# An attention block on one core: the programs of four engines written out, in place of loops

## The edit

`walk` loses its two loops: a Python loop runs over the 4 batches and 8 blocks while the program is built, so VectorE, ScalarE, GpSimd and SP get 32 written-out blocks in place of 18, with constant waits and addresses. With batch and block known as numbers, `c` (the place of the block in its batch, or its parity in a loop) becomes the block's own number. TensorE's program stays.

```diff
-        def walk(eng, enter, block, leave, last_apart=False):
-            def batch(b):
+        def walk(enter, block, leave):
+            for b in range(B):
                 enter(b)
-                for n in range(3):
+                for n in range(NB):
                     block(b, n, n)
-                with eng.Fori(0, (NB - 4) // 2) as i:
-                    block(b, i * 2 + 3, 3)
-                    block(b, i * 2 + 4, 4)
-                block(b, NB - 1, NB - 1)
                 leave(b)
-            batch(0)
-            if last_apart:
-                with eng.Fori(1, B - 1) as b:
-                    batch(b)
-                batch(B - 1)
-            else:
-                with eng.Fori(1, B) as b:
-                    batch(b)
...
-            walk(sp, enter, blk, leave, last_apart=True)
+            walk(enter, blk, leave)
...
-            walk(pool, enter, blk, leave, last_apart=True)
+            walk(enter, blk, leave)
...
-            walk(act, enter, blk, leave, last_apart=True)
+            walk(enter, blk, leave)
...
-            walk(dve, enter, blk, leave, last_apart=True)
+            walk(enter, blk, leave)
```

## What the kernel has to compute

```python
def att(x, q_w, q_b, k_w, k_b, v_w, v_b, gamma):
    B, C, H, W = x.shape
    N = H * W
    q = conv1x1(x, q_w, q_b).reshape(B, -1, N)
    k = conv1x1(x, k_w, k_b).reshape(B, -1, N)
    v = conv1x1(x, v_w, v_b).reshape(B, C, N)
    energy = jnp.einsum('bdi,bdj->bij', q, k)
    attn = jax.nn.softmax(energy, axis=-1)
    out = jnp.einsum('bcj,bij->bci', v, attn).reshape(B, C, H, W)
    return gamma * out + x

def forward(x, ...):
    out = bilinear_resize(x, H // 2, W // 2)
    out = jax.nn.relu(bn(conv1x1(out, conv1_w), bn1_s, bn1_b))
    out = att(out, q_w, q_b, k_w, k_b, v_w, v_b, att_gamma)
    out = jax.nn.relu(bn(out, bn2_s, bn2_b))
    out = bn(conv1x1(out, conv2_w), bn3_s, bn3_b)
    out = bilinear_resize(out, H, W)
    return jax.nn.relu(out + x)
```

## Baseline

| | |
|---|---|
| median of 3 runs | 2550.02 us (2547.13 to 2552.75) |
| profiled execution | 2549.65 us, span 2547.8 us |
| busy: TensorE matmul / VectorE / ScalarE / GpSimd | 2306.3 / 2072.6 / 1574.1 / 1578.1 us |
| mean granted TensorE clock | 0.977 of full speed |
| instruction fetches (two queues) | 212 packets, 2.21 MB |

### Its profile

How to read it: one execution, slowest core, us unless ns; L and a number is a source line. 1 busy time by engine, 2 the same in 40 slices (tenths; PEclk the granted TensorE clock), 3 DMA queues, 4 the chain that set the end, 5 groups by cost and what they waited for, 6 DMA issues and landing times.

```text
span 2547.8 us, 53356 instructions
## 1 busy us (share of the span) xinstructions
PE 2306.3 (91%) x15914; PEld 1633.7 (64%) x15914; DVE 2072.6 (81%) x3339; ACT 1574.1 (62%) x2897; POOL 1578.1 (62%) x1537
## 2 busy tenths in 40 slices
PE   4799999899999999899999999989999999999981
PEld 2377766667566666666747666666656777666660
DVE  7777788887778888788677888878767888888879
ACT  5456666667556666666746666666665666666662
POOL 7870088788338887777823888777860444444475
PEclk8899999999999999999999999999999999999995
DMA  6320022222102222222301222222210111111123
GB/s 206 108 92 1 1 91 99 84 96 103 42 34 92 100 87 95 94 82 98 105 30 48 95 99 99 91 84 99 100 59 17 67 61 64 62 63 66 66 100 132
DMA packets 59188, 204.59 MB, mean 80 GB/s; under 512 B 8736, under 2 KB 9824, under 8 KB 58976
## 3 DMA queue, kind: packets, MB, share of 16 engines
q1 hardware_dynamic: 40544, 135.26, 16.4%
q10 hardware_dynamic: 18432, 67.12, 6.4%
HBM read 135.24 MB, written 67.11 MB: 79 GB/s over the span
## 4 chain that ended last, share of the span: by engine, by line
POOL 34%; issue 27%; PE 24%; DVE 7%; POOLq 4%; ACT 1%; DVEq 0%; ACTq 0%
POOL ct L351 5%; PE acc L1005 5%; PE acc L1007 5%; PE acc L1006 5%; POOL xin L314 4%; POOL rt L339 3%; POOL cd L346 3%; POOL rd L334 3%; POOL dd L322 3%; POOL xin L318 3%; POOL y L344 3%; PE et L883 3%; POOL xin L316 2%; POOL dd L320 2%; PE acc L931 2%
## 5 line engine op out<-in xcount | busy, mean ns | idle before, releaser
L1005 PE MATMUL acc<-vh,ph 128*128 128x257 f16 x4096 | 1122.5, 274 | 31.3 <-DVE pl L675 29.5
L1007 PE MATMUL acc<-vh,pl 128*128 128x257 f16 x4096 | 1118.1, 273 | 0.0
L1006 PE MATMUL acc<-vl,ph 128*128 128x256 f16 x4096 | 1113.0, 272 | 0.0
L424 ACT ACTIVATE ph<-et 128x512 f16<-128x512 f32 x1024 | 608.7, 594 | 577.5 <-PE et L883 560.6
L675 DVE TENSOR_TENSOR pl<-et,ph 128x512 f16<-128x512 f32 x1024 | 697.7, 682 | 106.2 <-ACT et L425 79.8
L425 ACT ACTIVATE et<-et 128x512 f32<-128x512 f32 x1024 | 606.4, 592 | 0.0
L651 DVE TENSOR_REDUCE mx<-emx 128x1 f32<-128x512 f32 x637 | 436.3, 685 | 184.3 <-PE emx L871 175.6
L1006 PEld LDWEIGHTS acc<-vl,ph 128*128 128x128 f16 x4096 | 401.8, 98 | 276.2 <-issue 22.9
L1005 PEld LDWEIGHTS acc<-vh,ph 128*128 128x128 f16 x4096 | 401.0, 98 | 106.4 <-DVE pl L675 38.5
L883 PE MATMUL et<-qs,ks 98*128 (+1 forms) x1024 | 392.0, 383 | 68.1 <-DVE pl L675 66.8
L1007 PEld LDWEIGHTS acc<-vh,pl 128*128 128x128 f16 x4096 | 396.4, 97 | 56.7
(11 more groups left out here) (118 smaller groups left out, 2500.2 us busy)
## 6 DMA issues: line engine op xcount, KB each, us to landing
xres<-in_x SPq DMA_DIRECT2D x146, 512.0 KB, 4.3
out<-xres ACTq DMA_DIRECT2D x128, 512.0 KB, 2.6
xin<-in_x SPq DMA_DIRECT2D x110, 512.0 KB, 3.7
osb<-in_L_conv_conv_w SPq DMA_DIRECT2D x1, 256.0 KB, 7.6
osb<-in_L_conv_v_w SPq DMA_DIRECT2D x1, 256.0 KB, 7.7
hbuf<-in_L_conv_conv_w SPq DMA_DIRECT2D x1, 256.0 KB, 7.5
ident<-identity SPq DMA_DIRECT2D x1, 64.0 KB, 7.7
uw<-up_weights SPq DMA_DIRECT2D x1, 64.0 KB, 2.6
```

Of the source, the lines that this page charges most:

```text
L424: ops.activation(ph[:, t % 4, :], et[t % 2][:, :], ACT.Exp)
L1005: mm(acc[it][:, 0:C + 1], ph[:, tt % 4, pt], vh[:, tt, 0:C + 1], start=tt == 0, stop=False)
L1006: mm(acc[it][:, 0:C], ph[:, tt % 4, pt], vl[:, tt, :], start=False, stop=False)
L1007: last = mm(acc[it][:, 0:C + 1], pl[:, tt % 4, pt], vh[:, tt, 0:C + 1], start=False, stop=tt == JT - 1)
```

## A guess before measuring

The prediction took TensorE to set the pace in the blocks, in step with VectorE, on whose low weights its matmuls wait. 16 us for four jumps and 2 for the outer jump made 18 us off, near 2532 us, range 2516 to 2547.

## Timing with the edit

Run time went down by 1.2%.

| | before | after |
|---|---|---|
| median | 2548.95 us (2547.13 to 2552.75) | 2517.68 us (2517.38 to 2519.80) |
| ratio after / before | | 0.9877, 95% interval 0.986 to 0.9894 |
| instructions | 53356 | 46828 |

The kernel is 1.23% faster, 31 us. The times of before are those of all its runs beside the runs of after.

What follows compares the result with a forecast made beforehand.

Steps and rivals of the forecast that it cites:

- A jump costs 4.5 to 5.5 us, less in the last batch, 16 us in all: At the one jump between blocks in each batch: TensorE loses 4.5 and 5.5 us a jump, counted as 16 us for four.
- The outer loop's jump gives 2 us: Before the maxima of `a`: 2 of the 3.9 us idle counted, as the jump falls among TensorE's own waits.
- Constant waits in place of register waits should give nothing else: Inside loops, in stretches without a jump: no gain, since nothing lost there is put down to issue on VectorE.
- The strongest case against: In the 14 added blocks: VectorE stalls 3.9 us each, half reaching TensorE, 27 us in against 18 off, 2559 us; slower: 0.07.

## Looking back

### Why the prediction was right in size of the jumps and missed half of the gain

**The main cause.** The forecast was 18 us off the time; the change is worth 31 us (ratio 0.9877, 0.986 to 0.9894), and two things make it up in about equal parts. Jumps back: with registers kept and only the jumps taken away the ratio is 0.9935 (0.9918 to 0.9951), 0.65% or 16.6 us of 2549. Register arithmetic: the rest, 0.58% or 14.8 us; by the intervals, the split is good to some 4 us. With GpSimd as the only engine that keeps registers, and no jumps, the ratio is 0.9934 (0.9917 to 0.995), so its registers alone bring back all of that rest. With ScalarE as the only one it is 0.9882 (0.9866 to 0.9899), no different from the change itself. That the measured 2517.68 us lies in the predicted range of 2516 to 2547, 1.7 us from its end, is luck: no term of the forecast stands for the half that registers gave.

**A jump costs 4.5 to 5.5 us, less in the last batch, 16 us in all: right, as read from the matmuls missing beside each jump.** The blocks that held the jump were 72.18, 72.37, 71.53 and 66.82 us long before and 66.28, 66.99, 66.99 and 65.24 without jumps but with registers: 5.9, 5.4, 4.5 and 1.6 us, 17.4 together. The stall is mostly VectorE's. With VectorE alone in loops the jump blocks of the first and third batch took 72.7 us, with VectorE alone written out 67.9 and 68.5; some 1.5 us of these are what the jumps of the other engines still cost. The stall goes when the jump is announced at the head of the pass: the same blocks then took 66.3 and 66.9 us, and the 14.0 us of issue before VectorE's first instruction of a block shrank to 0.3. With 2, 4, 4 and 2 packets of the instruction queue in the stalls of the kernel before, and none there with the jump announced, this points to a wait for instructions, of up to 3.9 us on VectorE.

**The outer loop's jump gives 2 us: not seen.** The 3.9 us wait is gone, yet the block that starts the third batch, its first part included, took 152.0 us before and 153.6 after. The stretches that start the two middle batches lie between 151.2 and 154.3 us in all the kernels measured here, so 2 us can't be told there. The very first block, whose code had no loop in any kernel, likewise ended between 203.1 and 205.8 us; 1.9 us of the 32 us between the two profiled spans stand there and may not belong to the change.

**"Constant waits in place of register waits should give nothing else": this step failed.** It was read from VectorE alone, whose idle time has hardly any issue in it outside the jumps. But blocks without a jump fell as well: the fourth, fifth and seventh of each of the first three batches from between 66.3 and 67.15 us to a steady 66.0. GpSimd's registers alone are enough for this delay. GpSimd (POOL in the profile) does its operations in a chain, each waiting for the one before, and with a register the value of the wait is worked out in between: at the wait between `rt` and `y` GpSimd's sequencer ran 128 register operations in the kernel before (L341, 43 to 148 ns each), and none in the kernel after. That stood in the trace before, in GpSimd's waits for itself (us in all, times, longest):

```profile
POOL y L344 <- POOL rt L339: 20.0, 79, 0.3
POOL rt L339 <- POOL rd L334: 14.4, 64, 0.3
POOL xin L316 <- POOL xin L314: 12.2, 48, 0.5
POOL ct L351 <- POOL cd L346: 12.2, 48, 0.5
```

None of these rows is left after the change. With GpSimd as the only engine that keeps registers all four are back, at 20.9, 14.4, 12.1 and 15.8 us; with ScalarE or VectorE as the only one there is none. GpSimd had time to spare in most places, but a late operation of it can meet VectorE's adds in a worse phase: at the one place followed up, where GpSimd kept registers, a pair of adds took 3.19 us instead of 2.63 and TensorE's next weight load waited 1.98 us instead of 1.42.

**What VectorE's own registers cost is a matter of place, not of sum.** With VectorE alone in loops, blocks without a jump took 66.05 us in the first batch, where one value is in a register, and 67.28 in the middle batches, where two are. Yet with registers on all four engines and no jumps the middle blocks took 67.13, and with GpSimd's alone 66.98: the delays overlap and do not add. Over the 24 blocks without a jump (the first of each batch left out) VectorE alone in loops took 9.3 us more than the kernel after, GpSimd alone with registers 11.7, and the kernel before 11.0. So in the middle batches the registers of either engine are enough for most of the loss; only in the first batch are GpSimd's needed for it (1.6 us against 0.1). Through which instructions VectorE's registers reach TensorE, and every place where GpSimd's do, was not separated.

**The strongest case against, stalls for instructions in the written-out code at 2559 us, did not come.** VectorE has no wait on issue left in the kernel after, and the instruction queue that lost traffic moved 0.69 MB instead of 1.26.

### What to carry to other kernels

A jump back at the end of a loop body can cost an engine idle time on issue, here up to 3.9 us on VectorE; price it from the idle time on issue before the first instruction of the pass and from the matmuls missing in that stretch, the lower clock included. Then look at the engines off the pace too: short waits of an engine for its own last operation, up to 0.5 us each, are where register arithmetic showed here, and a side engine that runs late can hold up the pacing one, here by a pair of VectorE's adds that took 3.19 us in place of 2.63. When two engines each carry such a delay, freeing one of them may give little: the delays here overlapped. To see such losses, time equal blocks against each other to a tenth of a microsecond; averages and busy times did not show them here.

### What the hardware showed unexpectedly

Announcing a jump ahead took away the stall of up to 3.9 us between blocks, but left 3.0 us at the outer loop's jump, and the block behind the inner loop became 1.8 to 2.2 us longer in the middle batches (56.21 and 56.63 us against 54.45 and 54.46). The loops with the announcement ended at 0.9977 of the time where doing without jumps gave 0.9935. And GpSimd's register work cost about 15 us (0.9934 of the time against 0.9877) although GpSimd was busy for only 62% of the span.
